# Two chained attention layers on one core: other places for the bias jobs, the side transfers and the maximum jobs of the next image, and two waits moved

## The chip, the cores and the metric

The kernel runs on one core of a Trainium2 chip. The metric is the device time of one execution, in microseconds (us). Times of the profile come from one execution that the hardware profiler recorded.

## The reference

Sixteen images of 32 x 32 pixels with 192 channels pass through two layers. Each layer normalises its input by groups of six channels, runs attention with 12 heads of 16 channels over the 1024 pixels, and adds the result to its input.

```
x = x + L0(_gn(x))     # global attention
x = x + L1(_gn(x))     # neighbourhood attention

# L0: every pixel sees every pixel, with a bias by relative row and column
attn_bias = rel_h[:, :, :, :, None] + rel_w[:, :, :, None, :]
scores = q @ k.T * SCALE + attn_bias
out = softmax(scores) @ v @ w_proj.T + b_proj

# L1: a pixel sees its 7 x 7 neighbourhood and 16 register tokens
scores = where(mask_cat, q @ k_cat.T * scale, -1e30)
out = softmax(scores) @ v_cat @ out_w.T + out_b
```

## The kernel before

**Stages.** The program is a loop over images. One pass works on three images at once: the projection of L1 for image i-1 (`prep` 1), the attention of L0 for image i (`main` 0) and its output (`out` 0), the projection of L0 for image i+1 (`prep` 0), the attention of L1 for image i-1 (`main` 1) and its output (`out` 1). The loop makes 14 such passes; image 0 before it and image 15 after it have shortened ones, where some main stages have a plain list of jobs (`first_phases`) in place of a main stage.

**Steps.** A main stage is cut into steps: one group of score matmuls on TensorE, one exponential on ScalarE. L0 has 96 steps (six phases of 16, line 1141 writes the scores, line 1123 multiplies the probabilities with V once every two steps). L1 has 102 steps (three groups of heads of 34: two for the register tokens, line 1190, and four for each of eight key tiles, line 1194; line 1173 multiplies with V after every four, and line 1166 does it for the register tokens).

**Jobs between the steps.** The softmax is shifted by each query's maximum, which must be known before a phase starts. So between the steps TensorE works on jobs for later phases, and VectorE takes them up; all go through three banks in turn, a job waits until the third one before it is consumed, and every engine runs them in the written order.

- `max` jobs: 33 for each of six phases of L0 (two matmuls of line 1085, then the reduction of line 891), and 33 for each of three groups of L1 (lines 1093 and 1094, then line 897). The last of 33 transposes the maxima, and SyncE's queue moves them into the operand.
- `rel` jobs: four for each group g of four heads. Sixteen matmuls each (line 1061) of the queries in tile QA; ScalarE copies the high half to `xn` (line 702), VectorE subtracts the low half (line 878). After the fourth, `biases_away` sends them to DRAM on SyncE's queue. The first job of group g waits for `qa_in[g]` and, for g above 0, for `biases_out[g-1]`, because the tiles `relhi` and `rello` are reused.
- `fill` p and `ask` p: they bring the biases (SyncE's queue, four transfers of 256 KB) and the queries (ScalarE's queue, 512 KB and 256 KB) into slot p mod 3 of the tile AR, the operand of phase p. A fill waits for the biases of its group in DRAM. The first `max` job of phase p waits for both.

**Where each stands.** `plan_l0` and `plan_l1` place the jobs: `evenly(jobs, a, b)` spreads them from step a to step b, `(k, job)` puts one behind step k. In the L1 stage the jobs before are: 33 `max` of L1's last group in steps 0 to 25, the first four `rel` in steps 2 to 5, the second four in 24 to 27, and 82 `max` of L0 for the next image in 25 to 99.

**The side transfers.** In `prep` 0 SyncE's queue writes the queries to DRAM (24 transfers of 32 KB, line 501), group by group, and reads group 0 back to QA (`query_blocks`). Group 1 is read back with `fill` 0, group 2 with `fill` 2. The input of L1's residual is loaded to `xin` (line 560) in the middle of the L1 stage. POOL's queue copies the keys at the same time.

Of the kernel before, what the change touches and what calls it, by code (L numbers as in the profile page):

```python
# [29 lines left out]
G, GH = 3, 4  # L30
# [19 lines left out]
JOB_BANKS = ((4, 5, 7), (3, 4, 5))  # L50
TAIL = 3
RING = 2
EARLY = 16


def is_image(image, n):
# [84 lines left out]

def plan_l0(image, i1, n0):

    placed = evenly(max_jobs(0, image, 2)[EARLY:], 0, 20)
    placed += evenly(max_jobs(0, image, 3), 27, 45) + evenly(max_jobs(0, image, 4), 45, 61)
    placed += evenly(max_jobs(0, image, 5), 61, 77)
    placed += [(8 + n, job) for n, job in enumerate(rel_jobs(image, 2))]
    placed += [(16 * p - 33, ask(image, p)) for p in (3, 4, 5)] + [(16 * p - 32, fill(image, p)) for p in (3, 4, 5)]
    if i1 is not None:
        placed += evenly(max_jobs(1, i1, 0), 13, 32) + evenly(max_jobs(1, i1, 1), 77, 94)  # L150
    if n0 is not None:
        placed += [(40 + 10 * n, job) for n, job in enumerate(stat_jobs(0, n0))]
    return plan(STEPS[0], placed)


def plan_l1(image, i0, n0):

    last = [(65 + 5 * n, job) for n, job in enumerate(stat_jobs(1, i0) if i0 is not None else [])]
    if n0 is None:
        return plan(STEPS[1], evenly(max_jobs(1, image, 2), 5, 60) + last)  # L160
    placed = evenly(max_jobs(1, image, 2), 0, 25)
    placed += [(2 + n, job) for n, job in enumerate(rel_jobs(n0, 0))]
    placed += [(0, ask(n0, 0)), (5, fill(n0, 0)), (6, ask(n0, 1)), (6, fill(n0, 1))]
    placed += [(24 + n, job) for n, job in enumerate(rel_jobs(n0, 1))]
    placed += [(28, ask(n0, 2)), (28, fill(n0, 2))]
    placed += evenly(early_maxes(n0), 25, STEPS[1] - TAIL)
    return plan(STEPS[1], placed + last)


def early_maxes(image):  # L170

    return max_jobs(0, image, 0) + max_jobs(0, image, 1) + max_jobs(0, image, 2)[:EARLY]


def first_phases(image, *more):
# [40 lines left out]
def attention_kernel(nc, x, wqkv0, bqkv0, wo0, bo0, relh, relw, regs, wqkv1, bqkv1, wo1, bo1, out):  # L216
# [7 lines left out]
    with ctx:  # L224
# [84 lines left out]


        rel_done, relhi_done, rello_done = sem("rel_done"), sem("relhi_done"), sem("rello_done")
        queries_out = [sem(f"queries_out{g}") for g in range(G)]
# [24 lines left out]
        PER_QUERIES, PER_BIASES = 8 * 16, 4 * 16  # L337
# [84 lines left out]
        def _(sp):  # L422
# [39 lines left out]

            def query_blocks(im, g):

                sp.wait_ge(queries_out[g], (im + 1) * PER_QUERIES)
# [26 lines left out]

            def operands_out(im):

                for g in range(G):
                    if g == 1:
                        query_blocks(im, 0)
                    for s, (t, ready) in enumerate(((HI, hi_done), (LO, lo_done))):
                        sp.wait_ge(ready[0], im * G + g + 1)
                        for j in range(GH):  # L500
                            sp.dma_start(queries[g, s, :, :, j, :],
                                         t[D * j:D * j + D, g, :].rearrange("d (a n) -> d a n", a=4)
                                         ).then_inc(queries_out[g], 16)

            def moves(job):

                what, layer, image, part, n = job
                if what == "fill":
                    fill_slot(image, part)
                    if part in (0, 2):  # L510
                        query_blocks(image, part // 2 + 1)
                if what == "rel" and n == RELS - 1:
                    biases_away(image, part)
                if what == "max" and n == ITEMS[layer]:

                    sp.wait_ge(*consumed(job))
                    if layer == 0:
                        for v in range(VAR):
                            sp.dma_start(AR[96:97, part % SLOTS, v, :, :, :],
                                         mrow[0][:, part % SLOTS, :]).then_inc(mrow_in[0][part], 16)  # L520
                    else:
                        sp.dma_start(A1[ROWS_MAX[1]:ROWS_MAX[1] + 1, GH * part:GH * part + GH, :],
                                     mrow[1][:, part, :]).then_inc(mrow_in[1][part], 16)

            def stage(kind, L, im, after):
                if kind == "prep":
                    if L == 0:
                        filled = im * PER_AR
                        for p in range(0 if is_image(im, 0) else PHASES[0]):
                            sp.wait_ge(ar_in[p], filled)  # L530
                        operands_out(im)
                    else:
                        rows_to_operands(sp, L, im, 0, ((A1, 0, HI), (A1, 16, HI), (A1, 32, LO)), q_in)
                    if L == 0 and is_image(im, 0):
                        static_rows()
                if kind == "main" and L == 0 and not is_image(im, B - 1):
                    if not is_image(im, 0):
                        sp.wait_ge(out_in, im * 16)
                    sp.dma_start(xin[:], x_t[im + 1]).then_inc(xin_in, 16)
                for step, entries in enumerate(after):  # L540
# [12 lines left out]
                    if kind == "main" and L == 1 and step == STEPS[1] // 2:  # L553
                        seen = min(im + 3, B) if isinstance(im, int) else im + 3
                        moved, stored = seen * 4, im * 16 + 16
                        sp.wait_ge(xT_done[0], moved)
                        sp.wait_ge(nb_done[0], seen)
                        sp.wait_ge(out_in, stored)
                        sp.wait_ge(mid_out, stored)
                        sp.dma_start(xin[:], mid[im]).then_inc(mid_in, 16)  # L560
# [139 lines left out]
        def _(act):  # L700
# [20 lines left out]
            def rows_moved():  # L721

                while prepared:
                    pl, pi = prepared.pop()
                    for g in range(G if pl == 0 else 0):
                        act.wait_ge(queries_out[g], (pi + 1) * PER_QUERIES)
                    for k in range(2):
                        if pl == 1:
# [73 lines left out]
            def ask_queries(im, p):  # L802

                g, half = p // 2, p % 2
                act.wait_ge(queries_out[g], (im + 1) * PER_QUERIES)
# [137 lines left out]
        def _(pe):  # L943
# [261 lines left out]
            def deliver(L, im):  # L1205

                for t in range(TT):
# [3 lines left out]
                        last = nc.tensor.transpose(P[:, t, 128 * g:128 * g + 128],  # L1211
                                                   oraw[:, g, 128 * t:128 * t + 128], ident[:])
                    last.then_inc(ot_done[L], 1)
                if L == 0 or not (isinstance(im, int) and im + 2 >= B):
                    pe.wait_ge(ones_done[L], im + 1)
                for q in range(2):
                    pe.wait_ge(on_done[L], im * 2 + q + 1)
                    for t in range(4 * q, 4 * q + 4):
                        for c in range(2):
                            last = nc.tensor.transpose(P[0:CH, 2 * q + c, 128 * (t % 4):128 * (t % 4) + 128],  # L1220
                                                       onorm[:, t, c * CH:(c + 1) * CH], ident[:])
                    last.then_inc(ob_done[L], 1)
# [55 lines left out]
```

## Time and profile before

| | |
|---|---|
| time, median of 3 runs | 4924.43 us (4915.61 to 4928.53) |
| the profiled execution's own time | 4915.61 us |
| its span, first to last instruction | 4913.9 us |
| busy shares of the span | PE 92%, DVE 63%, ACT 53%, POOL 18% |
| mean granted TensorE clock | 0.948 |
| time of one pass of the loop | 295.4 us (the store of line 563 issues at 589.8 in the first pass and 4429.6 in the last: 3839.8 / 13) |

PE is TensorE's matmuls, PEld its weight loads, DVE VectorE, ACT ScalarE, POOL GpSimd, SP SyncE; a q behind the name means the engine's DMA queue. A full clock is 1.00, which is 2.4 GHz; 0.50 is 1.2 GHz. One pass is read closely, the one whose L0 stage starts at 2515 us: L0 to 2661, output and projection to 2689.4, L1 to 2783, output and next projection to 2811.5.

### The profile page before, as it was taken

Reading aid. Unit: us, or ns where it says so; the run is one execution under the profiler, and the core shown is the slowest. Engines: PE = TensorE matmul, PEld = TensorE weight load, DVE = VectorE, ACT = ScalarE, POOL = GpSimd, SP = SyncE. Lnnn points to the kernel's source line nnn. Section 1 sums busy time; section 2 is a strip of 40 time slices with the busy share of each in tenths; the row PEclk is TensorE's granted clock in tenths of the full one; section 3 lists DMA queues with packets and bytes.
Section 4 is the critical chain, followed back from the end, with each engine's and each line's share of the span. In section 5 each row is a group of like instructions: output and inputs, shape, how many; then the busy total and the mean of one; then the engine's idle time right before and its main releaser. Section 6 shows DMA issues by size and latency. Waiting matters only on the chain.

```text
span 4913.9 us, 97546 instructions
## 1 busy us (share of the span) xinstructions
PE 4514.1 (92%) x32598; PEld 2282.3 (46%) x32598; DVE 3083.1 (63%) x5558; ACT 2613.5 (53%) x3955; POOL 892.6 (18%) x1899
## 2 busy tenths in 40 slices
PE   3979999999999999989999999999999999999998
PEld 2334454544535445454544535445454544535444
DVE  2736667566676656667566676656766566676644
ACT  1443646555564555646555564555646455464564
POOL 3112021122102212022122112212022121112111
PEclk7787999999999999999999999999999999999998
DMA  6333244432424434144432424434144432434401
GB/s 129 79 69 74 46 100 84 99 79 60 88 62 99 94 68 89 44 100 87 99 79 55 93 62 99 94 67 90 44 99 87 99 76 49 96 67 99 87 14 40
DMA packets 235882, 386.26 MB, mean 79 GB/s; under 512 B 58396, under 2 KB 133728, under 8 KB 235360
## 3 DMA queue, kind: packets, MB, share of 16 engines
q1 hardware_dynamic: 189280, 266.13, 23.6%
q10 hardware_dynamic: 21504, 75.51, 7.6%
q0 software_dynamic: 24576, 37.80, 4.8%
q8 instruction: 311, 5.10, 0.5%
q14 instruction: 211, 1.73, 0.1%
HBM read 227.79 MB, written 88.08 MB: 64 GB/s over the span
## 4 chain that ended last, share of the span: by engine, by line
PE 73%; DVE 12%; issue 5%; DMA 4%; SPq 4%; ACT 2%; DVEq 0%; POOL 0%; ACTq 0%
PE P L1123 15%; PE P L1141 14%; PE P L1085 12%; DVE mx L891 8%; PE P L948 6%; PE P L949 6%; PE P L1061 5%; PE P L1173 3%; PE P L1093 3%; DMA QA<-queries 3%; PE P L1194 3%; DVE mxc L897 1%; PE P L1166 1%; SPq L467 1%; PE P L1211 1%
## 5 line engine op out<-in xcount | busy, mean ns | idle before, releaser
L891 DVE TENSOR_REDUCE mx<-P 128x1 f32<-128x512 f32 x3072 | 1925.0, 683 | 442.9 <-PE P L1085 434.2
L761 ACT ACTIVATE probs<-P 128x1024 f32<-128x1024 f32 x1536 | 1501.8, 1022 | 696.3 <-PE P L1141 695.8
L1085 PE MATMUL P<-K,AR 96*128 96x256 f16 x6144 | 1125.3, 285 | 33.1 <-DVE mx L891 19.8
L1141 PE MATMUL P<-AR,K 113*128 113x512 f16 x3072 | 920.1, 383 | 4.6 <-DVE mx L891 1.2
L777 ACT ACTIVATE probs<-P 128x320 f32<-128x320 f32 (+3 forms) x1632 | 631.3, 436 | 495.0 <-PE P L1194 413.9
L897 DVE TENSOR_REDUCE mxc<-P 128x1 f32<-128x336 f32 (+1 forms) x1536 | 648.4, 475 | 311.0 <-PE P L1094 307.4
L1123 PE MATMUL P<-probs,V 128*17 128x512 f32 x6144 | 813.5, 601 | 9.9 <-ACT probs L761 9.9
L1085 PEld LDWEIGHTS P<-K,AR 96*128 96x128 f16 x6144 | 531.6, 99 | 591.7 <-DVE mx L891 261.6
L1141 PEld LDWEIGHTS P<-AR,K 113*128 113x128 f16 x3072 | 215.1, 98 | 672.9 <-ACT probs L761 580.8
L1194 PE MATMUL P<-A,K 113*128 113x320 f16 (+2 forms) x1536 | 456.9, 306 | 10.1 <-ACT probs L777 9.1
L1093 PE MATMUL P<-K,A 112*128 112x320 f16 (+1 forms) x1536 | 400.8, 300 | 29.3 <-DVE mx L891 16.8
L1061 PE MATMUL P<-QA,Z 128*128 128x64 f16 x3072 | 269.0, 253 | 151.4 <-DMA QA<-queries 108.7
L702 ACT ACTIVATE xn<-P 128x512 f16<-128x512 f32 (+1 forms) x256 | 179.7, 704 | 423.8 <-PE P L1061 269.7
L702 ACT ACTIVATE oraw<-P 128x512 f32<-128x512 f32 (+1 forms) x288 | 213.0, 740 | 349.2 <-PE P L949 281.3
L409 POOL DMA_DIRECT2D K<-oraw x768 | 382.6, 505 | 0.4 <-issue 0.3
L636 POOL TENSOR_TENSOR scratch<-negone 96x1 f32<-96x1 f32 x160 | 31.2, 195 | 1858.3 <-ACT oraw L702 1779.5
L878 DVE TENSOR_TENSOR xn<-P,xn 128x512 f16<-128x512 f32 x192 | 132.4, 691 | 339.5 <-ACT xn L702 337.6
L1061 PEld LDWEIGHTS P<-QA,Z 128*128 128x128 f16 x3072 | 241.7, 114 | 170.6 <-issue 114.9
L666 POOL TENSOR_TENSOR nrm<-gs 96x2 f32<-96x2 f32 x32 | 6.0, 188 | 1672.6 <-DVE gs L881 1672.6
L913 DVE TENSOR_TENSOR oraw<-P,oraw 128x1024 f16<-128x1024 f32 x96 | 117.6, 1225 | 272.7 <-ACT oraw L702 272.7
L1173 PE MATMUL P<-probs,V 128*17 128x224 f32 (+3 forms) x3840 | 281.0, 388 | 0.0
L1094 PE MATMUL P<-K,A 112*128 112x16 f16 x1536 | 260.3, 174 | 0.0
(120 smaller groups left out, 3713.9 us busy)
## 6 DMA issues: line engine op xcount, KB each, us to landing
AR<-biases SPq DMA_DIRECT2D x384, 256.0 KB, 8.0
AR<-queries ACTq DMA_DIRECT2D x96, 512.0 KB, 5.8
biases<-xn SPq DMA_DIRECT2D x192, 256.0 KB, 2.6
AR<-queries ACTq DMA_DIRECT2D x96, 256.0 KB, 8.3
K<-oraw POOLq DMA_DIRECT2D x384, 64.0 KB, 4.7
xin<-in_x_dram SPq DMA_DIRECT2D x16, 768.0 KB, 9.5
queries<-oraw SPq DMA_DIRECT2D x384, 32.0 KB, 4.7
QA<-queries SPq DMA_DIRECT2D x192, 64.0 KB, 5.1
```

Source lines behind the costliest of these rows:

```text
L702: return nc.scalar.activation(out_, in_, ACT.Copy, scale=scale)
L761: nc.scalar.activation(probs[:, u % RING, j:j + 2, :], P[:, b:b + 2, :], ACT.Exp).then_inc(p_done[0], 1)
L777: nc.scalar.activation(probs[:, full % RING, j, 0:n], P[:, step % SCORES[1], 0:n], ACT.Exp).then_inc(p_done[1], 1)
L891: V_.reduce_max(mx[:, n // 2, n % 2:n % 2 + 1], bank, AX.X).then_inc(used, 1)
L897: V_.reduce_max(mxc[1][:, n:n + 1], bank[:, 0:W * (hi - lo) + REG], AX.X).then_inc(used, 1)
L1061: last = mm(bank[:, 64 * b:64 * b + 64], lhs, rhs, start=(s == 0), stop=(s == 1))
L1085: last = mm(bank[:, QD * (v % 2):QD * (v % 2) + QD], AR[0:ROWS_MAX[0], part % SLOTS, v, c, j, 128 * q:128 * q + 128], K0[0:ROWS_MAX[0], h, ...
L1093: mm(bank[:, 0:cols], lhs, K1[0:ROWS_MAX[1], h, W * lo:W * hi], start=True, stop=True)
L1123: last = mm(P[32 * j:32 * j + D + 1, 6, :], V[0][:, kt, GH * (p // 2) + j, :], probs[:, u % RING, j, :], start=(kt == 0), stop=(kt == TT - 1))
L1141: last = mm(P[:, j, :], K0[0:ROWS, h, 128 * kt:128 * kt + 128], AR[0:ROWS, p % SLOTS, kt // 2, :, j, :], start=True, stop=True)
L1173: last = mm(P[32 * j:32 * j + D + 1, 6 + half, a - 512 * half:b - 512 * half], V[1][:, u - 1, GH * g + j, :], probs[:, slot, j, a - lo:b - ...
L1194: last = mm(bank[:, 0:hi - lo], K1[0:ROWS, h, 128 * (u - 1):128 * u], A1[0:ROWS, h, lo:hi], start=True, stop=True)
```

## The change

The `rel` jobs, asks, fills and `max` jobs get other places. The queries' stores of groups 1 and 2 are issued together and share one semaphore, and QA of group 1 is read back right behind them, in `prep`, not with `fill` 0. The load of line 560 moves from the middle of the L1 stage to its start. In `out`, TensorE's wait for the row of ones stands behind the transposes of line 1220, not ahead of them. `EARLY` (16) is written as `ITEMS[0] // 2` (also 16).

```diff
 def plan_l0(image, i1, n0):
-    placed = evenly(max_jobs(0, image, 2)[EARLY:], 0, 20)
-    placed += evenly(max_jobs(0, image, 3), 27, 45) + evenly(max_jobs(0, image, 4), 45, 61)
-    placed += evenly(max_jobs(0, image, 5), 61, 77)
-    placed += [(8 + n, job) for n, job in enumerate(rel_jobs(image, 2))]
+    half = ITEMS[0] // 2
+    placed = evenly(max_jobs(0, image, 2)[half:], 0, 10)
+    placed += evenly(max_jobs(0, image, 3), 27, 43) + evenly(max_jobs(0, image, 4), 43, 59)
+    placed += evenly(max_jobs(0, image, 5), 59, 76)
+    placed += [(12 + n, job) for n, job in enumerate(rel_jobs(image, 2))]
...
-        placed += evenly(max_jobs(1, i1, 0), 13, 32) + evenly(max_jobs(1, i1, 1), 77, 94)
+        placed += evenly(max_jobs(1, i1, 0), 10, 27) + evenly(max_jobs(1, i1, 1), 77, 94)
...
 def plan_l1(image, i0, n0):
-    placed = evenly(max_jobs(1, image, 2), 0, 25)
-    placed += [(2 + n, job) for n, job in enumerate(rel_jobs(n0, 0))]
-    placed += [(0, ask(n0, 0)), (5, fill(n0, 0)), (6, ask(n0, 1)), (6, fill(n0, 1))]
-    placed += [(24 + n, job) for n, job in enumerate(rel_jobs(n0, 1))]
-    placed += [(28, ask(n0, 2)), (28, fill(n0, 2))]
-    placed += evenly(early_maxes(n0), 25, STEPS[1] - TAIL)
+    placed = evenly(max_jobs(1, image, 2), 0, 26)
+    placed += [(8 + n, job) for n, job in enumerate(rel_jobs(n0, 0))]
+    placed += [(17 + n, job) for n, job in enumerate(rel_jobs(n0, 1))]
+    placed += [(4, ask(n0, 0)), (5, ask(n0, 1)), (14, ask(n0, 2))]
+    placed += [(11, fill(n0, 0)), (11, fill(n0, 1)), (20, fill(n0, 2))]
+    placed += evenly(early_maxes(n0), 30, STEPS[1] - TAIL)
...
             def operands_out(im):
-                for g in range(G):
-                    if g == 1:
+                for k, (lo, hi) in enumerate(((0, 1), (1, G))):
+                    if k:
                         query_blocks(im, 0)
                     for s, (t, ready) in enumerate(((HI, hi_done), (LO, lo_done))):
-                        sp.wait_ge(ready[0], im * G + g + 1)
+                        sp.wait_ge(ready[0], im * G + hi)
...
             def moves(job):
                 if what == "fill":
                     fill_slot(image, part)
-                    if part in (0, 2):
-                        query_blocks(image, part // 2 + 1)
+                    if part == 2:
+                        query_blocks(image, 2)
...
                         operands_out(im)
+                        query_blocks(im, 1)
...
+                if kind == "main" and L == 1:
+                    (four waits)
+                    sp.dma_start(xin[:], mid[im]).then_inc(mid_in, 16)
                 for step, entries in enumerate(after):
...
-                    if kind == "main" and L == 1 and step == STEPS[1] // 2:
-                        (the same four waits and the same transfer)
...
             def deliver(L, im):
-                if L == 0 or not (isinstance(im, int) and im + 2 >= B):
-                    pe.wait_ge(ones_done[L], im + 1)
                 for q in range(2):
                     (the transposes of line 1220)
+                if L == 0 or not (isinstance(im, int) and im + 2 >= B):
+                    pe.wait_ge(ones_done[L], im + 1)
```

## Rows read from the trace of the kernel before

**Rows 1.** The page, part 4: the chain that ended last, by engine.

```profile
PE 73%; DVE 12%; issue 5%; DMA 4%; SPq 4%; ACT 2%; DVEq 0%; POOL 0%; ACTq 0%
```

**Rows 2.** Stretches of one pass: length, busy by engine, PEclk, DMA share, GB/s.

```profile
2515.10:2661.00 145.90, 140.64 (x1009) 55.52 (x1007) 102.20 (x192) 98.81 (x106) 17.07 (x36) 0.99 0.33 66
...
2689.40:2783.00 93.60, 84.10 (x762) 47.42 (x761) 70.25 (x130) 47.52 (x117) 17.02 (x36) 0.93 0.48 107
```

**Rows 3.** Waits of PE, 590 to 4430 us (13 passes): total, times, longest.

```profile
PE P L1061 <- DMA QA<-queries: 46.4, 14, 4.4
```

**Rows 4.** Timeline of PE in the L1 stage: start, us, idle before.

```profile
2691.31 0.64 PE L1061 MATMUL P<-QA,Z 128*128 128x64 f16 x16
...
2698.25 3.69 PE L1166 MATMUL P<-probs,vreg 128*128 128x512 f32 x4
...
2708.62 0.73 PE L1173 MATMUL P<-probs,V 128*17 128x320 f32 x8
...
2716.81 1.01 PE L1061 MATMUL P<-QA,Z 128*128 128x64 f16 x16 [3.20 <-DMA QA<-queries]
...
2726.79 1.19 PE L1173 MATMUL P<-probs,V 128*17 128x320 f32 x8
```

**Rows 5.** Timeline of SyncE's DMA queue, the same stage.

```profile
2687.16 10.96 SPq L501 DMA_DIRECT2D queries<-oraw  x16
2699.09 2.52 SPq L475 DMA_DIRECT2D biases<-xn  x4
2703.69 2.04 SPq L490 DMA_DIRECT2D AR<-biases  x4
2705.77 4.04 SPq L467 DMA_DIRECT2D QA<-queries  x4
```

**Rows 6.** DMA issues, us to landing, of 2697 to 2698, 2706 to 2710, 334 to 350.

```profile
queries<-oraw SPq DMA_DIRECT2D x2, 32.0 KB, 4.7
...
QA<-queries SPq DMA_DIRECT2D x4, 64.0 KB, 7.9
...
queries<-oraw SPq DMA_DIRECT2D x11, 32.0 KB, 11.7
```

**Rows 7.** Timeline of ScalarE: the asks of phases 0 and 1.

```profile
2689.92 0.84 ACTq L808 DMA_DIRECT2D AR<-queries  x2
...
2702.28 0.81 ACTq L808 DMA_DIRECT2D AR<-queries  x2
```

**Rows 8.** Part 3, the asks' queue: packets, MB, share; and one stretch as in rows 2.

```profile
q10 hardware_dynamic: 21504, 75.51, 7.6%
...
2672.40:2676.40 4.00, 3.88 (x18) 2.22 (x17) 1.61 (x3) 1.43 (x2) 0.00 (x0) 1.00 0.48 197
```

**Rows 9.** The L1 stage in two stretches as in rows 2, and DVE's timeline.

```profile
2689.40:2716.80 27.40, 22.31 (x205) 13.31 (x205) 16.16 (x37) 12.38 (x30) 14.26 (x28) 0.87 1.00 203
...
2726.30:2779.40 53.10, 49.30 (x430) 24.20 (x430) 48.30 (x84) 30.55 (x78) 2.75 (x8) 0.97 0.29 76
...
2739.88 6.05 DVE L891 TENSOR_REDUCE mx<-P 128x1 f32<-128x512 f32 x10
```

**Rows 10.** Timeline of PE in the L0 stage: the matmuls with V, every two steps.

```profile
2546.15 1.05 PE L1123 MATMUL P<-probs,V 128*17 128x512 f32 x8
...
2553.50 1.05 PE L1123 MATMUL P<-probs,V 128*17 128x512 f32 x8
...
2565.69 1.05 PE L1123 MATMUL P<-probs,V 128*17 128x512 f32 x8
...
2574.14 1.05 PE L1123 MATMUL P<-probs,V 128*17 128x512 f32 x8
2576.75 1.05 PE L1123 MATMUL P<-probs,V 128*17 128x512 f32 x8
```

**Rows 11.** Timeline of PE ahead of the loop: the two `first_phases` lists.

```profile
112.98 5.62 PE L1061 MATMUL P<-QA,Z 128*128 128x64 f16 x64 [42.92 <-DMA QA<-queries]
...
367.81 5.62 PE L1061 MATMUL P<-QA,Z 128*128 128x64 f16 x64 [14.60 <-DMA QA<-queries]
```

More of the change, by code:

```diff
@@ L52 @@
 RING = 2
-EARLY = 16
 def is_image(image, n):
@@ L160, in plan_l1 @@
         return plan(STEPS[1], evenly(max_jobs(1, image, 2), 5, 60) + last)
-    placed = evenly(max_jobs(1, image, 2), 0, 25)
-    placed += [(2 + n, job) for n, job in enumerate(rel_jobs(n0, 0))]
-    placed += [(0, ask(n0, 0)), (5, fill(n0, 0)), (6, ask(n0, 1)), (6, fill(n0, 1))]
-    placed += [(24 + n, job) for n, job in enumerate(rel_jobs(n0, 1))]
-    placed += [(28, ask(n0, 2)), (28, fill(n0, 2))]
-    placed += evenly(early_maxes(n0), 25, STEPS[1] - TAIL)
+    placed = evenly(max_jobs(1, image, 2), 0, 26)
[4 more added lines that the diff above has]
+    placed += evenly(early_maxes(n0), 30, STEPS[1] - TAIL)
     return plan(STEPS[1], placed + last)
 def early_maxes(image):
-    return max_jobs(0, image, 0) + max_jobs(0, image, 1) + max_jobs(0, image, 2)[:EARLY]
+    return max_jobs(0, image, 0) + max_jobs(0, image, 1) + max_jobs(0, image, 2)[:ITEMS[0] // 2]
 def first_phases(image, *more):
@@ L311, in attention_kernel @@
         rel_done, relhi_done, rello_done = sem("rel_done"), sem("relhi_done"), sem("rello_done")
-        queries_out = [sem(f"queries_out{g}") for g in range(G)]
+        queries_out = [sem(f"queries_out_set{k}") for k in range(2)]
         biases_out = [sem(f"biases_out{g}") for g in range(G)]
@@ L336, in attention_kernel @@
         PER_Q, PER_K, PER_QA, PER_AR = 12 * 16, 12 * 16, 4 * 16, 6 * 16
-        PER_QUERIES, PER_BIASES = 8 * 16, 4 * 16
+        PER_QUERIES, PER_BIASES = (8 * 16, 16 * 16), 4 * 16
         PER_MROW = (VAR * 16, 16)
@@ L463, in query_blocks @@
             def query_blocks(im, g):
-                sp.wait_ge(queries_out[g], (im + 1) * PER_QUERIES)
+                sp.wait_ge(queries_out[min(g, 1)], (im + 1) * PER_QUERIES[min(g, 1)])
                 for a in range(4):
@@ L493, in operands_out @@
             def operands_out(im):
-                for g in range(G):
-                    if g == 1:
+                for k, (lo, hi) in enumerate(((0, 1), (1, G))):
+                    if k:
                         query_blocks(im, 0)
                     for s, (t, ready) in enumerate(((HI, hi_done), (LO, lo_done))):
-                        sp.wait_ge(ready[0], im * G + g + 1)
[L500 to L503, printed above, removed]
+                        sp.wait_ge(ready[0], im * G + hi)
+                        for g in range(lo, hi):
+                            for j in range(GH):
+                                sp.dma_start(queries[g, s, :, :, j, :],
+                                             t[D * j:D * j + D, g, :].rearrange("d (a n) -> d a n", a=4)
+                                             ).then_inc(queries_out[k], 16)
             def moves(job):
@@ L539, in stage @@
                     sp.dma_start(xin[:], x_t[im + 1]).then_inc(xin_in, 16)
+                if kind == "main" and L == 1:
+                    seen = min(im + 3, B) if isinstance(im, int) else im + 3
+                    moved, stored = seen * 4, im * 16 + 16
+                    sp.wait_ge(xT_done[0], moved)
+                    sp.wait_ge(nb_done[0], seen)
+                    sp.wait_ge(out_in, stored)
+                    sp.wait_ge(mid_out, stored)
+                    sp.dma_start(xin[:], mid[im]).then_inc(mid_in, 16)
                 for step, entries in enumerate(after):
@@ L552, in stage @@
                         moves(job)
-                    if kind == "main" and L == 1 and step == STEPS[1] // 2:
[L554 to L560, printed above, removed]
                 if kind == "out" and L == 0:
@@ L724, in rows_moved @@
                     pl, pi = prepared.pop()
-                    for g in range(G if pl == 0 else 0):
-                        act.wait_ge(queries_out[g], (pi + 1) * PER_QUERIES)
                     for k in range(2):
-                        if pl == 1:
+                        if pl == 0:
+                            act.wait_ge(queries_out[k], (pi + 1) * PER_QUERIES[k])
+                        else:
                             act.wait_ge(q_in[k], (pi + 1) * PER_Q)
@@ L804, in ask_queries @@
                 g, half = p // 2, p % 2
-                act.wait_ge(queries_out[g], (im + 1) * PER_QUERIES)
+                act.wait_ge(queries_out[min(g, 1)], (im + 1) * PER_QUERIES[min(g, 1)])
                 src = queries[g, :, :, 2 * half:2 * half + 2, :, :].rearrange("s d a h n -> (s d) (a h n)")
```

## Prediction

> **What bounds the kernel now.** I read four views, in this order. First the chain that ended last: TensorE holds 73% of it, VectorE 12%, transfers only 4% [rows 1]. So a change pays where TensorE idles or runs at half clock, or where VectorE paces it. Second, one pass cut into stages. In the L0 stage TensorE is busy 140.6 of 145.9 us; in the L1 stage 84.1 of 93.6, at a mean clock of 0.93 [rows 2]. The L1 stage is the weaker one. Third, TensorE's waits: the one large wait is the first `rel` job of group 1 waiting for QA, 46.4 us in 13 passes, 3.6 us a pass [rows 3]. The reader is to see in the timeline where it sits: 3.2 us ahead of 2716.81, that is 27.4 us into the stage [rows 4]. Fourth, the L1 stage cut at that wait. In its first 27.4 us the DMA engines are busy all the time (share 1.00) and VectorE is busy 16.2 us; from 2726.3 to 2779.4 VectorE is busy 48.3 of 53.1 us [rows 9]. So the stage has a first part paced by transfers, with VectorE half idle, and a tail paced by VectorE.
>
> **The L1 tail.** The 82 early `max` jobs start at step 30, not 25, and end where they did. Before, six of them have been given out by the time step 29 ends (2726.79 + 1.2 = 2728). VectorE takes 0.605 us for each when nothing holds it up [rows 9]. Six more jobs in a tail that VectorE sets cost 6 x 0.605 = 3.6 us; half a microsecond comes back, as the tail no longer begins at half clock: 3.0 us. If VectorE had room in the tail this would be 0; it has 4.8 us in 53, most of it behind the two transposes of the maxima, so I keep 1 to 4.
>
> **The second `rel` group.** Before, its start at 27.4 us is followed by 51.4 + 11.2 = 62.6 us to the end of the last `max` (2779.4). After, steps 17 to 23, which lay ahead of it, lie behind it: they took 2708.6 to 2713.6, 5.0 us [rows 4]. The six `max` jobs that leave the stretch take 6 x 0.25 = 1.5 us off TensorE (two matmuls of line 1085 each), and about 0.8 us is added, because half clock now meets steps that TensorE sets. That is 62.6 + 5.0 - 1.5 + 0.8 + 3.0 = 69.9 us from the start of the group to the end. So the stage is 7.3 us minus what the group starts earlier: it breaks even if the group starts at 20.1 us.
>
> When can it start? TensorE itself is there at about 18.5 us: steps 0 to 5 without `rel` jobs 3.8, line 1166 at full clock 1.8 (half of the 3.69 it has behind the first group [rows 4]), two steps 0.9, steps 8 to 11 with the first group 6.9 plus 0.6 (the first group took 2691.31 to 2698.25 [rows 4]), five steps with the matmuls of V, in part at half clock, 4.5. It needs two transfers, and SyncE's queue runs them in order:
>
> - The last of the queries' stores is issued at 2698.1 and lands 4.7 us later, at 13.4 us into the stage [rows 5, 6]. Now both first asks are issued behind steps 4 and 5, at some 3.5 and 4.5 us, in the middle of these stores; before, one was at 0.5 and one at 12.9 [rows 7]. An ask keeps all 16 DMA engines for 7.6% x 4914 / 96 = 3.9 us [rows 8]. With three asks in flight these stores took 11.7 us to land [rows 6]. Bounds 13.4 and 20.4; I take 15.0.
> - QA of group 1: issue 2.0 to 4.0 us [rows 5], I take 2.4: 17.4. It lands before the next one, so it is not what decides.
> - The load of line 560, now ahead in the queue: issue 0.4 us, as for any single one here. Its 768 KB are as large as the store of line 563, which kept the DMA engines for 0.48 x 4.0 = 1.9 us [rows 8].
> - The biases of group 0 go only then. Their data are ready at about 15, so the queue is what holds them. Issue 2.5 us, to 20.3 [rows 5]. Before, the fill behind them went on at 2703.69, 2.1 us after their last issue [rows 5]: 22.4. On the same DMA engines are the load (1.9 us) and the third ask (3.9 us), which moved from step 28 to step 14 and so is issued at about 16 to 17 us. They delay the biases by 0 to 5.8 us; I take 2.6.
>
> That gives 25.0 us, with 18.5 (TensorE) and 28.2 as ends. TensorE then waits 6.5 us for `biases_out[0]`, where it waited 3.6 for QA. Behind that wait on TensorE stand the steps, so ScalarE and VectorE stop too, as they did before. The L1 stage becomes 7.3 - 2.4 = 4.9 us longer.
>
> The third ask is on ScalarE's queue and the biases on SyncE's, and the ask of phase 1, issued at 2702.3, shows how they share: issued ahead of `fill` 0 and QA, it did not keep QA from landing within 7.9 us [rows 6, 7], so neither queue goes wholly first. The Trainium skill (DMA: Bandwidth & Descriptors, "Queues, rings and completion order") says that each DMA engine goes round-robin between the rings it has work for, a packet at a time; by it the ask would take its turn from the biases and add most of its time to them, by strict order of arrival all of it or none. The row agrees with the rule.
>
> **The other transfers.** `fill` 0 goes at 25 us and, at 8 us, lands at 33; the first `max` of phase 0 comes 15.5 us behind the group's start, at 40. It is covered by 7 us; without the cover each us would be one of TensorE. `fill` 2 and its QA have 40 more steps. The load of line 560 was hidden before and is early now; it costs only what it does to the biases.
>
> **The L0 stage.** Before, steps 27 to 31 carry `max` jobs of both layers, 11 and 10 of them in the three pairs of steps from 2553.50 to 2565.69: 12.2 us. A pair with three L0 jobs takes 2.61 us (2574.14 to 2576.75), and the four pairs from 2565.69 to there, with 14 jobs, 11.06: two jobs more than four times three for 0.62, so 0.31 a job and 1.68 for the pair. The three pairs before 2553.50 have L1 jobs alone, 3.5 each, and take 7.35 [rows 10]: 0.22 for an L1 job. Apart, the same would be 3 x 1.68 + 11 x 0.31 + 10 x 0.22 = 10.6. The change keeps the two kinds apart: 1.6 us, and 0.7 for the thinner overlap of steps 13 to 19. Ends 0 and 4. Phases 3 to 5 in 16, 16 and 17 steps in place of 18, 16 and 16 have the same jobs at the same 0.31: nothing. The third `rel` group, 8 to 12, is only shifted: its QA landed long before. Total -2.3 us.
>
> **The rest.** The wait for the row of ones is moved past transposes. GpSimd writes that row inside the main stage, so nobody waits: 0. Ahead of the loop, both job lists waited for QA of group 1 behind the biases [rows 11]. Now it is read first, and the group starts when the biases have landed, 4 and 7 us earlier; of the first, `fill` 0 eats some: -9 us together.
>
> **Sum.** 14 passes x (4.9 - 2.3) = +36; image 15's L0 stage -2; ahead of the loop -9: +25 us. Against the profiled execution's 4915.6 that is 4940.6; the median of the runs shown is 8.8 us above that execution, so 4949.
>
> **Rivals.**
> - Faster: the biases are in time. If the asks are done before they come (they start 2.5 us after the stores, not in the way) and the load's data wait their turn, the group starts between TensorE's 18.5 and 22.4 us. For it: a quarter of the DMA work of this stretch, fill 0 and 1, has moved behind the biases. Against: three asks and the load moved ahead of them. At 18.5: 14 x (-1.6 - 2.3) - 11 = -66, 4859; at 21.5: 14 x (1.4 - 2.3) - 11 = -24, 4901. It decides below 21.8 us. Chance 0.25.
> - No difference: the group starts at 22 to 24 us, one wait takes the other's place, and what the tail loses L0 gains: 4911 to 4938. Chance 0.2.
> - Much slower: the stores land late, behind both asks, as with 11.7 us in rows 6. The group starts at 28.2 or later and L0 gains only 1: 14 x (8.1 - 1) - 10 = +89, 5014. Chance 0.1, within the slower side.
>
> **How the numbers follow.** My forecast has 0.45, so slower holds 0.55 with the last rival, faster 0.25, no difference 0.2. A measurement of this kernel tells about 0.3%, 15 us, from nothing. The range takes in most of the faster rival and the worse half of mine: 4885 to 4995. The forecast's own is 4940 to 4980.
>
> **What would show it.** Right: in the profile after, the wait at the second `rel` group is longer than 3.6 us, its releaser is the biases' transfer and no longer QA, and the biases' issue on SyncE's queue begins about 18 us into the stage, not 9.7. The L1 stage is over 95 us, VectorE above 90% busy in its tail; the pairs of steps 26 to 31 in L0 take under 3 us each. Wrong: the wait is gone or short, or VectorE has idle time in the tail although it has more jobs; then the kernel is faster. If L0 got longer, `max` jobs denser than 1.9 a step cost more than 0.31 us each.

## The result, and the profile after

The kernel after takes 5096.26 us (median of 4 runs, 5095.02 to 5107.8) against 4926.48 us before (median of 4 runs): ratio 1.0353, 95% interval 1.033 to 1.0377. It is slower by 170 us, and outside the range that was forecast.

The chain that ended last, by engine, of the kernel after; it answers to [rows 1]:

```profile
PE 67%; DVE 11%; SPq 7%; DMA 7%; issue 5%; ACT 2%; DVEq 0%; POOL 0%; ACTq 0%
```

TensorE lost 6 points of the chain, transfers and SyncE's queue gained as many. One pass cut into stages, as [rows 2] (length, busy by engine, PEclk, DMA share, GB/s); the last row is the L1 stage up to the start of the second `rel` group:

```profile
2610.40:2758.10 147.70, 140.46 (x1011) 55.93 (x1009) 101.74 (x192) 99.06 (x106) 17.14 (x36) 0.98 0.32 65
...
2786.40:2887.00 100.60, 83.32 (x739) 44.72 (x738) 68.82 (x127) 46.99 (x116) 17.08 (x36) 0.86 0.46 101
2786.40:2816.70 30.30, 17.97 (x157) 10.95 (x157) 12.20 (x27) 9.54 (x23) 14.32 (x28) 0.72 0.89 182
```

A pass takes 306.9 us, before 295.4. The stages' first instructions in eleven passes of each trace give the parts: the L1 stage 100.6 against 91.3 us on the mean (+9.3), the L0 stage 2.1 more, the outputs and projections next to nothing. The 93.6 us of [rows 2] are no match for the 100.6 here: that stretch reaches into the output. From 2689.4 to 2780.1, where the stage ends, it is 90.7 us with the same 739 matmuls, at a mean clock of 0.92. The L1 stage does the same work in more time, at 0.86.

TensorE's waits for transfers in 604 to 4595 us, 13 passes, as [rows 3]:

```profile
PE P L1063 <- DMA biases<-xn: 154.0, 13, 12.7
```

The wait is 11.8 us a pass, not 3.6, and its releaser is the biases' transfer. Where it sits, in TensorE's timeline of the L1 stage that starts at 2786.4 (answers to [rows 4]):

```profile
2789.67 1.96 PE L1168 MATMUL P<-probs,vreg 128*128 128x512 f32 x4
...
2792.88 0.64 PE L1063 MATMUL P<-QA,Z 128*128 128x64 f16 x16 [0.17 <-DVE mxc L899]
...
2798.98 2.05 PE L1063 MATMUL P<-QA,Z 128*128 128x64 f16 x16 [1.01 <-DVE xn L880]
...
2816.66 1.01 PE L1063 MATMUL P<-QA,Z 128*128 128x64 f16 x16 [10.67 <-DMA biases<-xn]
```

TensorE is at the group 19.6 us into the stage and gets to run it at 30.3. Now SyncE's queue in that stage, as [rows 5], and ScalarE's, as [rows 7]:

```profile
2785.55 10.63 SPq L502 DMA_DIRECT2D queries<-oraw  x16
2803.47 1.71 SPq L467 DMA_DIRECT2D QA<-queries  x4
2805.64 0.37 SPq L549 DMA_DIRECT2D xin<-mid  x1
2806.11 2.90 SPq L475 DMA_DIRECT2D biases<-xn  x4
2816.54 3.61 SPq L490 DMA_DIRECT2D AR<-biases  x8
```

```profile
2789.26 1.80 ACTq L810 DMA_DIRECT2D AR<-queries  x2
2791.20 1.26 ACTq L810 DMA_DIRECT2D AR<-queries  x2
...
2803.86 0.82 ACTq L810 DMA_DIRECT2D AR<-queries  x2
```

The queue has issued the last store at 2796.2 and then stands for 7.3 us at the readback of QA, which waits for those stores. It waits for all sixteen: the stores of groups 1 and 2 are issued together and share one semaphore. On the mean of eleven passes the eighth has landed at 10.8 us of the stage, the sixteenth at 17.0. Just before the readback goes, the DMA engines do nothing at all (last column but one):

```profile
2802.00:2803.50 1.50, 1.50 (x11) 0.27 (x10) 1.11 (x3) 0.32 (x1) 0.00 (x0) 0.50 0.00 0
```

The biases' data are complete about 2802.4 (the last `rel` job ends at 2801.0, then 0.6 on ScalarE and 0.7 on VectorE); their issue begins at 2806.1 and they land at 2816.5, 10.4 us later, where before it took 2703.69 - 2699.09 = 4.6 us [rows 5]. Times to landing in that stretch (KB each, median us), as [rows 6]: five of the stores, the load of line 549 (560 before), the biases:

```profile
queries<-oraw SPq DMA_DIRECT2D x5, 32.0 KB, 8.1
...
xin<-mid SPq DMA_DIRECT2D x1, 768.0 KB, 8.4
...
biases<-xn SPq DMA_DIRECT2D x4, 256.0 KB, 8.3
```

### The profile page after: what moved, and what is told of

It is laid out like the page before. It is cut to its first block, busy times and chain, and to the rows that moved or that the text cites. A ratio compares the mean times of both kernels' runs of the same rounds, so it can differ in the third digit from the quotient of the medians.

```text
span 5091.3 us, 97559 instructions
## 1 busy us (share of the span) xinstructions
PE 4528.1 (89%) x32598; PEld 2281.3 (45%) x32598; DVE 3073.3 (60%) x5558; ACT 2617.5 (51%) x3955; POOL 892.7 (18%) x1899
## 4 chain that ended last, share of the span: by engine, by line
PE 67%; DVE 11%; SPq 7%; DMA 7%; issue 5%; ACT 2%; DVEq 0%; POOL 0%; ACTq 0%
PE P L1125 15%; PE P L1143 13%; PE P L1087 12%; DVE mx L893 8%; PE P L950 5%; PE P L951 5%; SPq L502 4%; PE P L1175 4%; DMA queries<-oraw 4%; PE P L1095 3%; PE P L1063 3%; PE P L1196 3%; DMA biases<-xn 3%; PE P L1168 1%; SPq L467 1%
## 5 line engine op out<-in xcount | busy, mean ns | idle before, releaser
L893 DVE TENSOR_REDUCE mx<-P 128x1 f32<-128x512 f32 x3072 | 1900.7, 681 | 383.1 <-PE P L1087 376.3
L1087 PE MATMUL P<-K,AR 96*128 96x256 f16 x6144 | 1079.9, 281 | 40.7 <-DVE mx L893 16.9
L1087 PEld LDWEIGHTS P<-K,AR 96*128 96x128 f16 x6144 | 519.1, 98 | 582.7 <-DVE mx L893 310.5
L1175 PE MATMUL P<-probs,V 128*17 128x224 f32 (+3 forms) x3840 | 293.8, 402 | 0.0
```

Of the source, the lines that this page charges most:

```text
L893: V_.reduce_max(mx[:, n // 2, n % 2:n % 2 + 1], bank, AX.X).then_inc(used, 1)
L1087: last = mm(bank[:, QD * (v % 2):QD * (v % 2) + QD], AR[0:ROWS_MAX[0], part % SLOTS, v, c, j, 128 * q:128 * q + 128], K0[0:ROWS_MAX[0], h, ...
L1175: last = mm(P[32 * j:32 * j + D + 1, 6 + half, a - 512 * half:b - 512 * half], V[1][:, u - 1, GH * g + j, :], probs[:, slot, j, a - lo:b - ...
```

## The experiments

All ratios are to the kernel before, with the 95% interval. "Wait" is TensorE's wait for transfers in the loop, per pass.

| run | made from | ratio | pass, us | wait, us |
|---|---|---|---|---|
| before | | 1 | 295.4 | 3.6, QA |
| after | | 1.0353 (1.033 to 1.0377) | 306.9 | 11.8, biases |
| load_back | after | 1.0294 (1.0277 to 1.0311) | 305.1 | 9.5, biases |
| third_ask_back | after | 1.025 (1.0233 to 1.0267) | 303.5 | 8.4, biases |
| qa_behind_biases | after | 1.0232 (1.0215 to 1.0249) | 303.3 | 7.9, QA |
| group1_at_24 | after | 1.0203 (1.0186 to 1.022) | 302.5 | 7.8, biases |
| undo_three | after | 1.0035 (1.0021 to 1.0049) | 297.3 | 2.4, QA |
| l0_plan_alone | before | 1.0054 (1.0037 to 1.0071) | 296.9 | 3.5, QA |
| l0_apart | before | 0.9996 (0.9987 to 1.0006) | 295.6 | 3.7, QA |
| tail_alone | before | 1.0023 (1.0014 to 1.0033) | 296.5 | 3.6, QA |
| readback_in_prep | before | 1.003 (1.002 to 1.004) | 296.9 | 5.2, fill 0 |
| qa_ahead_of_fill | before | 0.9927 (0.991 to 0.9943) | 293.8 | 2.5, fill 0 |
| max_from_28 | before | 0.989 (0.9871 to 0.991) | 294.0 | none |
| phase1_later | before | 0.9828 (0.9811 to 0.9844) | 290.6 | none |

**The load back in the middle of the stage.**

```diff
-                if kind == "main" and L == 1:
-                    (four waits, the load of xin)
                 for step, entries in enumerate(after):
...
+                    if kind == "main" and L == 1 and step == STEPS[1] // 2:
+                        (four waits, the load of xin)
```

> The kernel after, with the load of line 560 back in the middle of the L1 stage. After stands at 1.035 of before; its second rel group starts 30.2 us into the L1 stage. Theory A (the biases of group 0 hold the group, and everything ahead of them on SyncE's queue or beside them on the DMA engines adds to that): the biases go 0.5 us earlier and have 1.9 us less beside them, the group starts at about 27.8 us, 2.4 us x 14 passes = 34 us less, ratio to before about 1.028. Theory B (the load's packets wait their turn, the third ask alone delays the biases): below 7 us less, ratio 1.034 to 1.035.

Theory A. The wait is 2.3 us shorter. On the mean of eleven passes the biases are issued 1.0 us earlier, and from first issue to landing they take 9.9 us, not 11.0.

```profile
PE P L1063 <- DMA biases<-xn: 124.1, 13, 10.2
```

**The third ask back at step 28.**

```diff
-    placed += [(4, ask(n0, 0)), (5, ask(n0, 1)), (14, ask(n0, 2))]
+    placed += [(4, ask(n0, 0)), (5, ask(n0, 1)), (28, ask(n0, 2))]
```

> The kernel after, with the third ask back behind step 28 of the L1 stage. An ask keeps the DMA engines 3.9 us. Theory A (biases and ask share the engines while both are in flight): the biases land 2 to 3.9 us earlier, the group starts at 26.3 to 28.2 us, 28 to 55 us less, ratio to before 1.024 to 1.030. Theory B (the biases are slow because of SyncE's own queue: the readback of QA and the load ahead of them): no change, ratio 1.034 to 1.036.

Theory A again: 3.5 us of wait, close to the 3.9 us for which an ask keeps the DMA engines [rows 8]. The ask is on another engine's queue than the biases, and nearly all of its time came out of them: from first issue to landing they take 7.4 us on the mean, not 11.0.

```profile
PE P L1063 <- DMA biases<-xn: 108.8, 13, 9.2
```

**QA of group 1 read back behind the biases.**

```diff
                 if what == "rel" and n == RELS - 1:
                     biases_away(image, part)
+                    if part == 0:
+                        query_blocks(image, 1)
...
                         operands_out(im)
-                        query_blocks(im, 1)
```

> The kernel after, with QA of group 1 read back behind the biases of group 0, so that SyncE's queue does not stand still until the queries' stores have landed. Theory A (the waiting readback blocks the queue): the biases' issue begins at 16.3 us into the L1 stage, not 19.7; biases and QA land at about 26 us, the wait is shorter by about 4 us x 14, and the stage ahead of the loop gets back most of the 9.6 us for which the queue stood: 64 us less, ratio to before about 1.022. Theory B (the DMA engines are full, order does not matter): QA lands where the biases did, ratio 1.033 to 1.036.

Theory A: 3.9 us less wait, and the releaser is QA again. Ahead of the loop the first store of line 563 is issued at 323.7 us, not 331.3: the readback that waited in `prep` had cost 7.6 us there, since the static rows and with them the first biases stood behind it in the queue. That is the term that I had with the other sign.

**The second `rel` group back in steps 24 to 27.**

```diff
-    placed += [(17 + n, job) for n, job in enumerate(rel_jobs(n0, 1))]
+    placed += [(24 + n, job) for n, job in enumerate(rel_jobs(n0, 1))]
-    placed += [(11, fill(n0, 0)), (11, fill(n0, 1)), (20, fill(n0, 2))]
+    placed += [(11, fill(n0, 0)), (11, fill(n0, 1)), (28, fill(n0, 2))]
```

> The kernel after, with the second rel group back in steps 24 to 27 of the L1 stage and fill 2 at 28. Theory A (the biases land at 30.2 us whatever TensorE does until then; seven steps of 5 us go ahead of the wait): the wait is 11.8 - 5 = 6.8 us, the L1 stage 5 us shorter, 70 us less, ratio 1.021. Theory B (the steps moved ahead of the group were needed behind it, as cover for the rel jobs' own latency or for the fills): under 28 us less, ratio 1.030 to 1.035.

Theory A: the pass is 4.4 us shorter, and so is the L1 stage. The biases land at the same time (30.7 us into the stage on the mean, in both), and steps are what covers a late transfer: seven of them ahead of this wait are worth 4.4 us.

**All three undone.**

```diff
 the kernel after, with the edits of load_back, third_ask_back and qa_behind_biases
```

> The kernel after with the load of line 560 back in the middle, the third ask back at step 28 and QA of group 1 read back behind the biases, all three. Alone they shortened the wait at the second rel group from 11.8 us to 9.5, 8.4 and 7.9. Theory A (the three add up, as each takes its own part of the queue or of the DMA time): the wait is 2.1 us, 9.7 x 14 + 8 = 144 us less, ratio to before about 1.006 to 1.008, which is what plan_l0 (1.0054) and the later tail (1.0023) cost alone. Theory B (each hides the same gap): the wait stays at 5 us or more, ratio above 1.014.

The three add up. The wait falls to 2.4 us; alone they took 2.3, 3.5 and 3.9 off 11.8, which leaves 2.1. The L1 stage is back at 91.3 us, as before. What is left of the ratio is L0's plan: 1.9 us a pass outside the L1 stage. 1.0035 is less than l0_plan_alone and tail_alone make together: the wait is 1.2 us a pass shorter than before, about what the later tail costs (1.1).

```profile
PE P L1064 <- DMA QA<-queries: 30.9, 13, 3.3
```

**L0's plan alone, and the jobs kept apart.**

```diff
 l0_plan_alone: the kernel before, plan_l0 as after
 l0_apart: the kernel before, and
-    placed = evenly(max_jobs(0, image, 2)[EARLY:], 0, 20)
+    placed = evenly(max_jobs(0, image, 2)[EARLY:], 0, 8)
-        placed += evenly(max_jobs(1, i1, 0), 13, 32) + evenly(max_jobs(1, i1, 1), 77, 94)
+        placed += evenly(max_jobs(1, i1, 0), 12, 27) + evenly(max_jobs(1, i1, 1), 77, 94)
```

> The kernel before with only plan_l0 of the kernel after. Its L0 stage in the profile after is 147.7 us against 146.0, and image 0's 141.4 against 134.1. Theory A (rel jobs between max jobs of L1 cost more than the two kinds of max jobs apart give back): 1.7 x 15 + 7 = 32 us more, ratio 1.0065. Theory B (the prediction's -2.3 us holds, and what L0 lost after comes from the other edits): 35 us less, ratio 0.993.

> The kernel before, with the third rel group of L0 kept apart from all max jobs: 17 max jobs of L0 in steps 0 to 8, rel jobs in 8 to 11 as before, 33 max jobs of L1 in 12 to 27. Theory A (max jobs of both layers in the same steps cost 1.6 to 2.3 us a pass; what cost more than that in plan_l0 of the kernel after is rel jobs between max jobs of L1): 14 x 2.3 = 32 us less, ratio 0.993. Theory B (jobs denser than two a step cost as much as the mixture did): ratio 0.998 to 1.003.

L0's plan costs 1.9 us a pass outside the L1 stage (theory A), and the jobs kept apart gain nothing (theory B). The gain that I had read is there: in l0_apart the three pairs of steps that took 12.2 us before [rows 10] take 9.1 (steps 26 to 31; the time between these two matmuls with V):

```profile
2270.03 1.05 PE L1123 MATMUL P<-probs,V 128*17 128x512 f32 x8
...
2279.15 1.05 PE L1123 MATMUL P<-probs,V 128*17 128x512 f32 x8
```

But those three pairs hold fewer jobs than before, and the steps that got them are longer. On the mean of eleven passes the time to the stage's first matmul with V is 5.2 us, before 3.4, and the eleven pairs behind it take 35.2 us, before 34.2. The pass is 295.6 us, before 295.4: no gain.

The plan after also puts the `rel` jobs among the L1 maxima. The three pairs of steps 12 to 17 take 17.0 us in the kernel after, and one of the matmuls with V takes 1.91 us in place of 1.05:

```profile
2626.20 1.05 PE L1125 MATMUL P<-probs,V 128*17 128x512 f32 x8
...
2638.60 1.91 PE L1125 MATMUL P<-probs,V 128*17 128x512 f32 x8
2643.21 1.05 PE L1125 MATMUL P<-probs,V 128*17 128x512 f32 x8
```

Not all of that is loss, as the `rel` jobs cost time before as well. An estimate, from pairs read on the mean of eleven passes and the prediction's own prices (1.68 us a pair, 0.31 and 0.22 a `max` job [rows 10]): before, the pairs of steps 8 to 11 take 9.5 us, of which the four `rel` jobs 4.9; after, the pairs of steps 12 to 17 take 16.6 us, of which the `rel` jobs 9.0. That is 4 us more for the same jobs, where the pairs of steps 26 to 31 give back 3.6 (8.6 us, before 12.2). No run moves the `rel` jobs alone.

Image 0's L0 stage has no L1 maxima. It is 134.0 us long before and 141.3 in l0_plan_alone; over all runs 134.0 to 136.9 with the plan before and 141.3 to 143.2 with the plan after. l0_apart, at 138.0, is little above the former. More than half of the 7.3 us of l0_plan_alone is in the pairs of steps 24 to 27, 9.3 us against 5.4: the first `max` job of phase 3 waits for its biases, and the granted clock drops to 0.50 behind the wait (last column but two, columns as in [rows 2]).

```profile
211.67 1.38 PE L1086 MATMUL P<-K,AR 96*128 96x256 f16 x6 [2.08 <-DMA AR<-biases]
...
212.00:214.00 2.00, 2.00 (x13) 0.60 (x11) 1.76 (x3) 0.00 (x0) 0.00 (x0) 0.50 0.16 52
```

The timelines show why. The third `rel` group now ends four steps later, so its biases go to DRAM later, and `fill` 3 stands behind them on SyncE's queue: it is issued 28.8 us into the stage, before at 22.8. The kernel after has the same wait there (2.0 us); l0_apart, where the `rel` jobs stay at step 8, has none.

**The tail alone.**

```diff
-    placed += evenly(early_maxes(n0), 25, STEPS[1] - TAIL)
+    placed += evenly(early_maxes(n0), 30, STEPS[1] - TAIL)
```

> The kernel before with one number changed: the 82 early max jobs start at step 30 of the L1 stage, not 25. Theory A (VectorE sets the L1 tail, 0.605 us for each job pushed into it): 3 us x 14 passes = 42 us more, ratio to before 1.0085; VectorE's first job of line 891 comes later and its idle time in the tail shrinks. Theory B (the tail has room: the 4.8 us of idle time take up the jobs): no change, ratio 0.998 to 1.002.

Between the theories. The L1 stage is 1.6 us longer on the mean of eleven passes, and the pass 1.1 us, not 3.0. The tail of one pass, as [rows 9]:

```profile
2737.10:2792.50 55.40, 51.33 (x430) 25.10 (x427) 50.19 (x86) 29.71 (x75) 2.77 (x8) 0.94 0.28 69
```

VectorE is 91% busy in it, as it was before (48.3 of 53.1), and the tail is 2.3 us longer. So VectorE does set the tail. That the whole stage grows by less is what the prediction's sum had, too: 3.0 us for the six jobs in the tail and 1.5 us off for leaving the stretch ahead make 1.5, and 1.6 is measured. Theory A had left the 1.5 us out.

**QA read back in `prep`, alone.**

```diff
                     fill_slot(image, part)
-                    if part in (0, 2):
-                        query_blocks(image, part // 2 + 1)
+                    if part == 2:
+                        query_blocks(image, 2)
...
                         operands_out(im)
+                        query_blocks(im, 1)
```

> The kernel before with one part of the change: QA of group 1 is read back at the end of prep 0, behind the queries' stores; all jobs, asks and fills where they were. Theory A (SyncE's queue stands until the stores have landed, but here only one ask is in flight, so that is at 13.4 us of the L1 stage): QA lands by 19 us, the biases go at 15.5 and land at 20, fill 0 lands at about 28; TensorE passes the second rel group without a wait and waits 3 to 4 us at the first max of phase 0 instead, ratio in the loop alone 0.998 to 1.001, and some 5 us are lost ahead of the static rows; in all 0.998 to 1.002. Theory B (the readback in prep is by itself what made the kernel after slow): ratio 1.01 or more.

The ratio, 1.003, is a little above what theory A allowed and far from theory B. QA is no longer waited for, and the first `max` job of phase 0 waits 5.2 us a pass in place of it, more than expected.

```profile
PE P L1086 <- DMA AR<-biases: 67.8, 13, 6.3
```

But theory A's reason did not come true: SyncE's queue hardly stands. The readback is issued 0.6 us behind the last store, 11.1 us into the stage that starts at 2697.3, not at 13.4; on the mean of eleven passes it stands 1.6 us, in the kernel after 7.5.

```profile
2696.30 11.49 SPq L501 DMA_DIRECT2D queries<-oraw  x16
2708.41 1.71 SPq L467 DMA_DIRECT2D QA<-queries  x4
2710.24 2.65 SPq L475 DMA_DIRECT2D biases<-xn  x4
```

So this is not the whole edit of the kernel after. Here the stores of group 1 come first and have a semaphore of their own, so the readback waits for the eighth store. There it waits for the sixteenth, and a second ask goes out among the stores. Ahead of the loop, where both kernels issue the same three asks, the readback stands 5.1 us behind the stores here (first two lines) and 9.6 us in the kernel after:

```profile
46.90 10.18 SPq L501 DMA_DIRECT2D queries<-oraw  x16
62.16 1.70 SPq L467 DMA_DIRECT2D QA<-queries  x4
...
47.47 10.29 SPq L502 DMA_DIRECT2D queries<-oraw  x16
67.35 1.70 SPq L467 DMA_DIRECT2D QA<-queries  x4
```

By these lines the stores issued together under one semaphore make a good part of what the early readback costs. No run takes that part of the change alone.

**Steps towards a faster version.**

```diff
 qa_ahead_of_fill:
+                    if part == 0:
+                        query_blocks(image, 1)
                     fill_slot(image, part)
-                    if part in (0, 2):
-                        query_blocks(image, part // 2 + 1)
+                    if part == 2:
+                        query_blocks(image, 2)
 max_from_28: the same, and early_maxes from step 28
 phase1_later: the same as qa_ahead_of_fill, and
-    placed += [(0, ask(n0, 0)), (5, fill(n0, 0)), (6, ask(n0, 1)), (6, fill(n0, 1))]
+    placed += [(0, ask(n0, 0)), (5, fill(n0, 0)), (22, ask(n0, 1)), (26, fill(n0, 1))]
```

> The kernel before, with QA of group 1 read back ahead of fill 0, not behind it; nothing else. The queries' stores have landed at 13.4 us of the L1 stage, and SyncE's queue is free at 12.2. Theory A (order in SyncE's queue alone made the wait of 3.6 us): QA is issued at about 13.5 and lands by 22 us, TensorE is there at 24.2, the wait is gone, 14 x 3.4 = 48 us less and some 8 us ahead of the loop, ratio 0.988 to 0.991; fill 0, 2 us later, is still covered. Theory B (what is gained there is lost again, as the first max jobs of phase 0 then wait for fill 0): ratio 0.995 to 1.000.

The readback in front of the fill gains 0.73%, less than theory A said, as part of the wait moved to fill 0:

```profile
PE P L1087 <- DMA AR<-biases: 32.0, 13, 2.9
```

> The kernel before, QA of group 1 read back ahead of fill 0, and the early max jobs from step 28, not 25. Theory A (fill 0 has landed by step 28, and jobs pushed into the tail cost 0.16 us each, as the run that started them at 30 showed): the wait of 2.6 us for fill 0 is gone for 0.5 us in the tail, ratio 0.987 to 0.990. Theory B (the wait was free time in which the tail's jobs could have run): ratio 0.992 to 0.994, no better than the readback ahead of the fill alone.

The wait is gone, as theory A said. By the medians that is 0.4% more than qa_ahead_of_fill, but the two intervals meet at 0.991, and in the profiled executions the pass is no shorter (294.0 us against 293.8). So a gain over qa_ahead_of_fill is not shown.

> A version meant to beat both: the kernel before, QA of group 1 read back ahead of fill 0, and ask 1 and fill 1 moved from step 6 to steps 22 and 26 of the L1 stage, since phase 1's first max job comes about 33 jobs later. Theory A (what is left of the wait, 2.6 us at the first max of phase 0, is fill 0 sharing the DMA engines with ask 1 and fill 1): that wait is gone as well, the pass is 3.5 to 4 us shorter than before's, ratio 0.987 to 0.990. Theory B (fill 0 is late because of its own queue, and the ask beside group 1's biases delays fill 2): ratio 0.992 to 0.996.

It gains more than theory A: 4843.12 us, ratio 0.9828. The L1 stage is 86.8 us on the mean, 4.5 less than before, where the waits were 3.6. SyncE's queue in one pass; the stage starts at 2652.3:

```profile
2662.07 2.52 SPq L475 DMA_DIRECT2D biases<-xn  x4
2664.64 2.01 SPq L467 DMA_DIRECT2D QA<-queries  x4
2666.76 2.54 SPq L490 DMA_DIRECT2D AR<-biases  x4
...
2677.48 2.41 SPq L490 DMA_DIRECT2D AR<-biases  x4
```

With ask 1 and fill 1 out of the way, the same transfers land sooner. First QA and fill 0 here (median us), then fill 0 in qa_ahead_of_fill, which differs by ask 1 and fill 1 alone:

```profile
QA<-queries SPq DMA_DIRECT2D x4, 64.0 KB, 2.3
...
AR<-biases SPq DMA_DIRECT2D x4, 256.0 KB, 4.9
...
AR<-biases SPq DMA_DIRECT2D x4, 256.0 KB, 9.3
```

At least part of the rest is the clock. TensorE no longer idles ahead of the second group, so its first two `rel` jobs run at 0.63 us each; behind the wait of the kernel before they took 1.01 [rows 4] and 1.06.

```profile
2676.43 0.63 PE L1063 MATMUL P<-QA,Z 128*128 128x64 f16 x16
2677.03 0.63 PE L1063 MATMUL P<-QA,Z 128*128 128x64 f16 x16
```

## Why the prediction was wrong

The direction, the place and the releaser were right: a longer wait at the second `rel` group, ended by the biases and no longer by QA. Two steps failed: the time at which the biases of group 0 land, and the gain in L0. The size was wrong by a factor of seven, and it lay beyond even the last rival. By the terms of the sum:

- **Start of the second group: 25.0 us forecast, 30.3 measured**, above my upper end of 28.2. TensorE's arrival was near (18.5 forecast, 19.6 measured). Two terms were too small. The stores landed at 17.1 us, not 15.0; the queue stood until then for the sixteenth of them. QA's issue and the load's followed as forecast. Then the biases took 10.4 us from first issue to landing, where I had 2.5 + 2.1 + 2.6 = 7.2. I had let the load and the third ask add "0 to 5.8 us, I take 2.6"; the runs put 2.3 us on the load (1.0 of it an earlier issue) and 3.5 us on the ask. QA's own 256 KB, just ahead of them, I had not counted; no run shows their part alone. The start makes 5.3 us a pass, 74 us of the 145 us by which the sum missed.
- **What a given start costs: confirmed.** My formula, 7.3 us minus what the group starts earlier, gives 10.2 us for a start at 30.3; measured +9.3 on the mean, 9.9 in the pass shown. The tail is not where the excess is: its six jobs had 3.0 - 1.5 = 1.5 us in the formula, and tail_alone measures 1.6. More likely it is in steps 17 to 23, which the formula has at 5.0 us and group1_at_24 at 4.4.
- **L0: -2.3 us forecast, +2.1 measured.** One step that failed is the arithmetic of the overlapping maxima: I took 12.2 us of actual time against a linear sum of 10.6 and booked the difference as gain. l0_apart takes the overlap away and gains nothing, since the jobs' time comes back in the steps that they move to. The other is the shift of the third `rel` group, costed at nothing: it now stands among L1 maxima. l0_plan_alone shows the sum of both, +1.9. By the estimate above the `rel` jobs there cost 4 us more; alone they were not tried. Denser `max` jobs, which I had named as the reason if L0 got longer, are not the main one: the pairs of steps 18 to 25 carry four L1 jobs each and take 2.5 us on the mean, and 1.68 + 4 x 0.22 is 2.6. This term makes 4.4 us a pass, 62 us.
- **Ahead of the loop: -9 us forecast, +15.2 measured** at the first store of line 563. In the profiles 7.8 us of it have come about when image 0's stage starts: the readback in `prep` holds up the static rows until all sixteen stores have landed, and qa_behind_biases gives 7.6 us back. The stage itself makes 7.3, more than half of them by the late `fill` 3, which I had not looked at. The second job list did start its group earlier, as forecast. At the first store of the loop the kernel after is still 14.5 us late. 24 us. The halves are rough: image 0's stage starts at 164.0 and 170.5 us in qa_ahead_of_fill and max_from_28, which do the same up to there. But it starts at 178.4 to 180.5 in the four runs with the early readback of the kernel after, and at 169.0 and 168.8 in the two that put it behind the biases.
- **Nothing for the row of ones' wait**: no wait of TensorE for it shows in the profile after, and undo_three, which keeps that edit, is accounted for without it. It was not run alone.

These three misses are 74 + 62 + 24 = 160 us; the formula's excess, some 1 us a pass, goes the other way.

The chance for slower was right to be the largest. What the upper end of 28.2 us lacked was the prediction's own bound for the stores: it put the biases' time at its worst (+5.8) but left the stores at 15.0, with 20.4 as their bound. With both, the end is 33.6, and 30.3 lies inside. Nor was the middle value for the biases a fair one. The DMA engines are full while the biases are in flight (share 0.92 from 2806.1 to 2816.5), and what the load and the ask added together is near the upper end of the 5.8 us that I had allowed. The Trainium skill (DMA: Bandwidth & Descriptors, "Issuing engines are not separate DMA queues") says that transfers started by different engines run on the same 16 DMA engines and interleave; third_ask_back agrees, as an ask on ScalarE's queue took 3.5 us from biases on SyncE's.

## What to carry to other kernels

Where the DMA engines are full, price a transfer that is moved ahead of an awaited one at its whole time on them, whichever queue issues it, and add such prices up rather than taking middles. On an in-order queue, look at each wait twice: what exactly it waits for, and what stands behind it. A readback that waits for its own group's stores stood 1.6 us in the queue on the mean; one that waits for the last of two groups', with one ask more among them, stood 7.5, and the next items were what TensorE needed. And transfers that are needed late belong behind those needed soon: moving two of them out of the crowded stretch, with the readback ahead of the fill, was worth 1.7%, more than any placing of jobs that was tried.

## What the runs showed of the hardware

A clock that is low stays low through this wait. In the kernel after, TensorE ran at half clock from about 2800, idled from 2806, and the granted clock of these stretches (last column but two) is still 0.50 at the end of the wait and behind it:

```profile
2804.00:2806.00 2.00, 2.00 (x13) 0.99 (x9) 1.87 (x4) 1.29 (x4) 0.00 (x0) 0.50 0.65 161
...
2814.00:2816.00 2.00, 0.00 (x0) 0.00 (x0) 0.00 (x0) 0.00 (x0) 0.00 (x0) 0.50 0.79 302
...
2818.00:2820.00 2.00, 2.00 (x23) 1.01 (x16) 1.20 (x3) 0.75 (x2) 0.00 (x0) 0.50 0.98 250
```

In the kernel before, the shorter wait at the same place met a full clock, and the clock fell at its end:

```profile
2714.00:2716.00 2.00, 0.00 (x0) 0.00 (x0) 0.00 (x0) 0.00 (x0) 0.00 (x0) 1.00 1.07 237
2716.00:2718.00 2.00, 1.19 (x19) 1.10 (x20) 0.00 (x0) 0.14 (x1) 0.00 (x0) 0.67 1.04 207
2718.00:2720.00 2.00, 2.00 (x29) 1.24 (x31) 1.08 (x2) 1.38 (x3) 0.00 (x0) 0.50 0.44 90
```

So a wait can cost more than its length: in the kernel before, a stage with 3.6 us of wait was 4.5 us longer than the one without it in phase1_later. That kernel also moved two transfers, so not all of the 0.9 us need be the clock's.
